# A graph attention kernel: x transposed by the host, loads reordered, first V sums moved ahead of the edge windows

### What does this kernel compute?

```python
def gat_conv(x, src, dst, W, a_src, a_dst, b):
    h = (x @ W).reshape(N, H, C)
    as_n = (h * a_src).sum(-1)
    ad_n = (h * a_dst).sum(-1)
    e = leaky_relu(as_n[src] + ad_n[dst], 0.2)
    p = exp(e - segment_max(e, dst)[dst])
    alpha = p / (segment_sum(p, dst)[dst] + 1e-16)
    return segment_sum(alpha[:, :, None] * h[src], dst).reshape(N, H * C) + b

x1 = relu(x @ W_ah + b_ah)
xs = [relu(gat_conv(x1, src, dst, W_l, a_src_l, a_dst_l, b_l)) for l in range(3)]
node_emb = concatenate(xs, axis=1)
x = layernorm(x + relu(node_emb @ W_out + b_out))
```

### What does the change do?

The host lays x out transposed, feature-major, in the three groups of nodes that x1 uses, and W_ah so that each load is one contiguous run on each partition. The transposes on TensorE and their copies on ScalarE are gone. The first group of x is loaded in three parts; W_ah blocks and the other groups of x are loaded by ScalarE behind x1's outputs. Twelve x1 steps stand ahead of the windows, the first six of them before the transposes that lead to the table. The vectors of layer 0 and two blocks of W are loaded at the very start, and two V blocks are reduced ahead of the windows. The vectors have two buffers, so those of the next layer are loaded during the sums of one. The edge loads of the first three batches now run without V loads between them. Scratch of the window keys moves to other places.

```diff
-X1_HEAD = 6
+X1_HEAD = 12
+V_HEAD = 2
+G0_PARTS = 3
...
-        aB, o = view(R_ROWS, o, KP, (2, D))
+        aB0, o = view(R_ROWS, o, KP, (2, D))
+        aB = [aB0, view(R_HOUT, 0, KP, (2, D))[0]]
...
+            def load_a(l):
+
+                if l >= 2:
+                    sp.wait_ge(S["v_made"], 2 * HEADS * KT * (l - 1))
+                sp.dma_start(aB[l % 2].rearrange("p w f -> p (w f)"),
+                             a_all[l:l + 1].rearrange("l w f -> l (w f)").broadcast_to((KP, 2 * D))).then_inc(a_in[l], 16)
...
+            load_a(0)
+            for k in range(V_HEAD):
+                load_v(0, k)
 
             sp.wait_ge(S["table_sb"], 1)
...
-                if i == 1:
-                    sp.dma_start(aB.rearrange("p w f -> p (w f)"),
-                                 a_all[0:1].rearrange("l w f -> l (w f)").broadcast_to((KP, 2 * D))).then_inc(a_in[0], 16)
-                    for k in range(VSLOTS):
-                        sp.dma_start(Wv[:, k], W_all[0, k * KP:(k + 1) * KP]).then_inc(wv_in[k], 16)
-
-            for k in range(VSLOTS, KT):
-                load_v(0, k)
-            for l in range(1, LAYERS):
-                sp.wait_ge(S["v_made"], 2 * HEADS * KT * l)
-                sp.dma_start(aB.rearrange("p w f -> p (w f)"),
-                             a_all[l:l + 1].rearrange("l w f -> l (w f)").broadcast_to((KP, 2 * D))).then_inc(a_in[l], 16)
-                for k in range(KT):
+                if i == 2:
+                    for k in range(V_HEAD, V_HEAD + VSLOTS):
+                        load_v(0, k)
+                    load_a(1)
+
+            for l in range(LAYERS):
+                for k in range(V_HEAD + VSLOTS if l == 0 else 0, KT):
                     load_v(l, k)
+                    if (l, k) == (1, VSLOTS):
+                        load_a(2)
...
             def load_x(g):
 
                 t0, w = GROUPS[g]
-                for rows in ROWS16:
-                    act.dma_start(xin[rows, t0:t0 + w], x.rearrange("(t p) f -> p t f", p=PT)[rows, t0:t0 + w]
-                                  ).then_inc(x_in[g], 16)
...
-            load_x(0)
+                act.dma_start(xT[g].rearrange("p k n -> p (k n)"),
+                              xT_rows[:, KT * PT * t0:KT * PT * (t0 + w)]).then_inc(x_in[g], 16)
+
             load_w_ah(0)
+            for i in range(G0_PARTS):
+                kk = slice(KT // G0_PARTS * i, KT // G0_PARTS * (i + 1))
+                wide = GROUPS[0][1] * PT
+                act.dma_start(xT[0][:, kk].rearrange("p k n -> p (k n)"),
+                              xT_rows[:, kk.start * wide:kk.stop * wide]).then_inc(x0_in[i], 16)
             load_w_ah(1)
-            load_x(1)
-            load_w_ah(2)
-            load_w_ah(3)
-            load_x(2)
-            load_w_ah(4)
-            load_w_ah(5)
...
+                if i + 2 < KT:
+                    load_w_ah(i + 2)
+                elif i + 2 - KT < len(GROUPS) - 1:
+                    load_x(i + 3 - KT)
...
+            for k in range(V_HEAD):
+                reduce_v(0, k)
             dve.sem_inc(S["more_read"], 1)
...
             for l in range(LAYERS):
-                for k in range(KT):
+                for k in range(V_HEAD if l == 0 else 0, KT):
                     reduce_v(l, k)
...
-            xT_group(0)
-            for s in range(X1_HEAD):
+            for s in range(KT):
+                x1_step(s)
+            pe.wait_ge(S["reach_sb"], 1)
+            for w in range(2):
+                ins = nc.tensor.transpose(bank(2)[0:NW, w * 128:w * 128 + PT], reach[:, w], ident[0:PT, 0:PT])
+            ins.then_inc(S["reachT_ps"], 1)
+            pe.wait_ge(S["ab_sb"], 1)
+            mm(bank(3)[0:1, 0:NW], ab[:, 0:1], ident[0:NW, 0:NW], start=True, stop=True)
+            mm(bank(3)[0:1, NW:2 * NW], ab[:, 2:3], ident[0:NW, 0:NW], start=True, stop=True).then_inc(S["rows_ps"], 1)
+
+            for s in range(KT, X1_HEAD):
                 x1_step(s)
...
+    xT = i["x"].T.reshape(KT, KP, N).transpose(1, 0, 2)
+    xT = np.concatenate([xT[:, :, t * PT:(t + w) * PT].reshape(KP, KT * w * PT) for t, w in GROUPS], axis=1)
...
-        "W_ah": i[p + "W_ah"],
+        "x": i["x"], "xT": xT, "edges": edges,
+        "W_ah": i[p + "W_ah"].reshape(KT, KP, KT, KP).transpose(2, 1, 0, 3).reshape(KT, KP, KT * KP),
```

More of the change, by code:

```diff
@@ L39 @@
 X1_STEPS = KT * len(X1_ORDER)
-XT_AFTER = (-1, 1, 2)
 HALF = D // 2
@@ L69, in x1_upto @@
     return min(X1_HEAD + w + 1, X1_STEPS)
[L72 to L77, removed]
 def x1_whole(m):
-    return x1_use(KT + 2 * m + 1) + 1
+    return KT + 2 * m + 2
 def block_after(b):
@@ L89, in batch_of, with gnn_program @@
     return [i for i, (a, z) in enumerate(BATCHES) if a <= w < z][0]
-def gnn_program(nc, x, edges, W_ah, b_ah, W_all, a_all, b_all, W_out, b_out, out):
+def gnn_program(nc, x, xT_rows, edges, W_ah, b_ah, W_all, a_all, b_all, W_out, b_out, out):
     f32, f32r, f16, bf16 = mybir.dt.float32, mybir.dt.float32r, mybir.dt.float16, mybir.dt.bfloat16
@@ L148, in gnn_program @@
         mask, _ = view(R_MASK, 0, PT, (NT, N), bf16)
[L150 to L159, removed]
+        e_int, o = view(R_CNT, 0, PT, (GP * GE,), i32)
+        e_f, o = view(R_CNT, o, PT, (GP * GE,))
+        lowest, o = view(R_CNT, o, PT, (GP,))
+        highest, o = view(R_CNT, o, PT, (GP,))
+        reaches, o = view(R_CNT, o, PT, (2, NW, GP))
+        win_lo, o = view(R_CNT, o, PT, (NW,))
+        win_hi, o = view(R_CNT, o, PT, (NW,))
+        to_end, o = view(R_CNT, o, PT, (GP,))
+        group_end, o = view(R_CNT, o, PT, (GP,))
+        reach, o = view(R_CNT, o, PT, (2, NW))
         x1T, _ = view(R_X1, 0, KP, (KT, N))
         x1_lo = rounded("x1_lo", "R_X1", 0, (KT, N))
-        xin, _ = view(R_XIN, 0, PT, (NT, D))
         x1_hi = rounded("x1_hi", "R_XIN", 0, (KT, N))
-        xT, o = view(R_W, 4, KP, (KT, N))
+        xT, o = [], 4
+        for g0, w in GROUPS:
+            v, o = view(R_W, o, KP, (KT, w * PT))
+            xT.append(v)
         W_ah_sb = []
@@ L170, in gnn_program @@
             W_ah_sb.append(v)
+        key_t, o = view(R_W, o, KP, (CPW * max(z - a for a, z in BATCHES),))
         stage, o = view(R_ROWS, 0, PT, (NT, RING), f16)
         Wv, o = view(R_ROWS, o, KP, (VSLOTS, D))
-        aB, o = view(R_ROWS, o, KP, (2, D))
+        aB0, o = view(R_ROWS, o, KP, (2, D))
+        aB = [aB0, view(R_HOUT, 0, KP, (2, D))[0]]
         v, o = view(R_ROWS, o, KP, (KT, KP))
         W_ah_sb.append(v)
+        key_j, o = view(R_ROWS, o, KP, (CPW * max(z - a for a, z in BATCHES),))
         ones, o = view(R_EXP, 0, KP, (ONES, BLOCKS * PT * EPR), f16)
@@ L183, in gnn_program @@
         Wa, o = view(R_EXP, o, KP, (2, C), bf16)
-        key_room_more, o = view(R_EXP, o, KP, (4 * CPW,))
-        key_room, _ = view(R_HOUT, 0, KP, (4 * CPW * max(z - a for a, z in BATCHES),))
+        key_e, o = view(R_EXP, o, KP, (2 * CPW * max(z - a for a, z in BATCHES),))
+        key_room = (key_e, key_j, key_t)
+        key_more, o = view(R_EXP, o, KP, (4 * CPW,))
+        key_room_more = (key_more[:, 0:2 * CPW], key_more[:, 2 * CPW:3 * CPW], key_more[:, 3 * CPW:4 * CPW])
         ones_more, o = view(R_W, 0, KP, (BLOCKS * PT * EPR,), f16)
@@ L274, in gnn_program @@
         S = {n: sem(n) for n in names}
+        x0_in = [sem(f"x0_in{i}") for i in range(G0_PARTS)]
         x_in = [sem(f"x_in{g}") for g in range(len(GROUPS))]
@@ L312, in _ @@
             sp.dma_start(b_all_sb[:], b_all).then_inc(S["small_in"], 16)
+            def load_a(l):
[3 more added lines that the diff above has]
+                             a_all[l:l + 1].rearrange("l w f -> l (w f)").broadcast_to((KP, 2 * D))).then_inc(a_in[l], 16)
             def load_v(l, k):
                 i = KT * l + k
-                sp.wait_ge(S["v_made"], 2 * HEADS * (i - VSLOTS + 1))
+                if i >= VSLOTS:
+                    sp.wait_ge(S["v_made"], 2 * HEADS * (i - VSLOTS + 1))
                 sp.dma_start(Wv[:, i % VSLOTS], W_all[l, k * KP:(k + 1) * KP]).then_inc(wv_in[i % VSLOTS], 16)
+            load_a(0)
+            for k in range(V_HEAD):
+                load_v(0, k)
             sp.wait_ge(S["table_sb"], 1)
@@ L505, in _, with load_w_ah @@
         def _(act):
+            def load_w_ah(m):
+                act.dma_start(W_ah_sb[m].rearrange("p k f -> p (k f)"), W_ah[m]).then_inc(wah_in[m], 16)
             def load_x(g):
                 t0, w = GROUPS[g]
-                for rows in ROWS16:
-                    act.dma_start(xin[rows, t0:t0 + w], x.rearrange("(t p) f -> p t f", p=PT)[rows, t0:t0 + w]
-                                  ).then_inc(x_in[g], 16)
-            def load_w_ah(m):
-                act.dma_start(W_ah_sb[m], W_ah.rearrange("(k p) f -> p k f", p=KP)[:, :, m * KP:(m + 1) * KP]
-                              ).then_inc(wah_in[m], 16)
-            load_x(0)
-            load_w_ah(0)
-            load_w_ah(1)
-            load_x(1)
-            load_w_ah(2)
-            load_w_ah(3)
-            load_x(2)
```

(54 more changed lines are left out.)

### What did one profiled run look like?

One profiled execution on the slowest core, in us unless ns is written; L12 is line 12 of the kernel. 1 busy time (PEld: TensorE's weight loads), 2 busy tenths in 40 slices (PEclk: granted clock), 3 DMA queues, 4 the chain that ended last, 5 costly groups with the idle time before them and its releaser, 6 DMA issues. The chain is left out here.

```text
span 1050.8 us, 14537 instructions
## 1 busy us (share of the span) xinstructions
PE 973.0 (93%) x5620; PEld 903.0 (86%) x5620; DVE 760.8 (72%) x1055; ACT 372.9 (35%) x542; POOL 22.0 (2%) x34
## 2 busy tenths in 40 slices
PE   1999993789999998799999999999999999999997
PEld 1677761279999998799999999999999968999996
DVE  2679977574699995999899899898887554423322
ACT  0445441021222211554555646555555381101100
POOL 1000000000000000000100100001001010000000
PEclk9999997789999998899999999999999999999999
DMA  9500035124244434522531624432933144332200
GB/s 192 133 7 5 1 114 189 42 99 129 95 132 153 153 106 135 133 80 84 122 86 39 147 60 108 87 85 74 356 85 111 38 118 161 103 118 80 97 30 30
DMA packets 65346, 108.10 MB, mean 103 GB/s; under 512 B 17219, under 2 KB 49060, under 8 KB 64271
## 3 DMA queue, kind: packets, MB, share of 16 engines
q1 hardware_dynamic: 43700, 66.36, 21.4%
q10 hardware_dynamic: 17547, 22.44, 8.1%
q0 software_dynamic: 4048, 18.60, 7.0%
HBM read 80.31 MB, written 27.08 MB: 102 GB/s over the span
## 5 line engine op out<-in xcount | busy, mean ns | idle before, releaser
L1245 PE MATMUL ps<-R_W 125*125 125x193 f32 x2400 | 399.7, 328 | 8.4 <-DMA R_W<-h_dram 5.7
L1245 PEld LDWEIGHTS ps<-R_W 125*125 125x125 f32 x2400 | 393.1, 188 | 12.0 <-DMA R_W<-h_dram 6.1
L660 ACT ACTIVATE R_W<-R_EXP,s 125x1250 f32<-125x1250 f32 x120 | 161.2, 1344 | 167.6 <-PE ps L1245 116.7
L940 DVE SCALAR_TENSOR_TENSOR R_W<-R_W,R_CNT 125x1250 f32<-125x1250 f32 x120 | 174.4, 1454 | 3.8 <-ACT R_W L660 1.8
L899 DVE CUSTOM_DVE_ANT_0 R_ROWS<-R_MASK,R_ROWS 125x1250 bf16<-125x1250 bf16 x100 | 138.5, 1453 | 0.7 <-ACTq L613 0.7
L1205 PE MATMUL ps<-Wl_hi,x_hi 128*125 128x384 f32 x360 | 123.7, 344 | 0.0
L1205 PE MATMUL ps<-Wl_lo,x_hi 128*125 128x384 f32 x360 | 123.3, 342 | 0.0
L1205 PE MATMUL ps<-Wl_hi,x_lo 128*125 128x384 f32 x360 | 123.1, 342 | 0.0
L1316 PE MATMUL ps<-Wo_hi,xs_hi 128*125 128x384 f32 x324 | 109.6, 338 | 0.3 <-PE ps L1294 0.3
L1316 PE MATMUL ps<-Wo_lo,xs_hi 128*125 128x384 f32 x324 | 109.3, 337 | 0.0
L1316 PE MATMUL ps<-Wo_hi,xs_lo 128*125 128x384 f32 x324 | 109.2, 337 | 0.0
(11 more groups left out here) (146 smaller groups left out, 821.1 us busy)
## 6 DMA issues: line engine op xcount, KB each, us to landing
xs_dram<-R_XIN POOLq DMA_DIRECT2D x18, 625.0 KB, 9.3
h_dram<-R_HOUT ACTq DMA_DIRECT2D x30, 336.0 KB
R_W<-h_dram SPq DMA_DIRECT2D x12, 840.0 KB
R_ROWS<-as_dram SPq DMA_DIRECT2D x12, 625.0 KB, 3.8
R_EXP<-u_dram SPq DMA_DIRECT2D x6, 1250.0 KB, 6.4
R_X<-u_dram SPq DMA_DIRECT2D x6, 1250.0 KB, 5.7
R_ROWS<-in_W_all SPq DMA_DIRECT2D x18, 384.0 KB, 4.4
Wo_sb<-in_W_out POOLq DMA_DIRECT2D x1, 6912.0 KB, 27.9
```

Source lines behind the costliest of these rows:

```text
L660: nc.scalar.activation(prob[r % PSLOTS], expo[:, r % XSLOTS], ACT.Exp, bias=s02[:, r % NT, ds(2 * p + r // NT, 1)]).then_inc(S["exp_done"], 1)
L940: nc.vector.scalar_tensor_tensor(out=prob[r % PSLOTS], in0=prob[r % PSLOTS], scalar=HUGE, in1=cntT[:, r % NT], op0=ALU.min, op1=ALU.mult). ...
L1245: ins = mm(ps[0:PT, o:o + HW], prob[r % PSLOTS][:, t * PT:(t + 1) * PT], hB[:, q, j], start=(j == 0 and t % 2 == 0), stop=(j == NT - 1), s ...
```

### How fast was the old version?

| | before |
|---|---|
| time, median of 3 | 1054.61 us |
| the profiled execution's own time | 1052.47 us |
| its span | 1050.8 us |
| TensorE busy (PE) | 973.0 us, 93% |
| VectorE busy (DVE) | 760.8 us, 72% |
| ScalarE busy (ACT) | 372.9 us, 35% |
| mean granted TensorE clock | 0.977 of full speed |

### What was expected?

TensorE's front was taken to be set by VectorE's chain of edge columns, window slots and V sums. Savings of 2.5 + 5.5 + 14 = 22 us, perhaps 1 us more from the clock, gave 1031 us, range 1025 to 1039.

### Faster or slower?

New time over old: 0.9735, so faster.

The kernel after the change takes 1026.22 us (median of four runs, 1024.96 to 1026.92), the kernel before 1054.32 us in the same comparison: 28.1 us less, a ratio of 0.9735 (95% interval 0.9723 to 0.9748). The profiled execution's span went from 1050.8 to 1023.3 us at the same mean granted clock of 0.977.

The account below looks back on a forecast made before the run.

Parts of the forecast that it names:

- start: VectorE's wait for the first edge columns: slots begin earlier, but edge-load spacing takes most back; 2.5 us of gain kept.
- windows: VectorE's 50 window slots: both waits for TensorE's transposes of later x groups, 2.07 and 3.40 us, go; 5.5 us.
- V sums: VectorE's sums behind the windows: two blocks move ahead and the second buffer closes gaps, 16 us, less 2 given back: 14.
- What sets the end: Front of the last chain: TensorE stands 26.2 us before the first score product, waiting for VectorE's V sums after the windows.
- The clock: TensorE's granted clock, 0.70 from 160 to 200 us, falls less in the shorter gap: perhaps 1 us more.
- The other side: Early a and V loads hold up x, table and edges; slots start 15 us later, V loads stall: 1060 us; slower given 0.02.

### Why was the prediction right, and which terms were off?

The prediction was 1031 us, range 1025 to 1039, chance of faster 0.95; measured were 1026.22 us. The forecast sum was 22 us, and 28.1 came, so the time lies near the lower end of the range. All three terms were too small: start 2.5 for 3.1 us, windows 5.5 for 7.4, V sums 14 for 16.6; the last 1.0 us lies behind the scores and in the spread between executions (the spans differ by 27.5 us).

- **What sets the end.** It was said that TensorE, busy for 93% of the time, only waits in front for VectorE, and that the sum has to be taken along VectorE's edge columns, windows and V sums. This held. The reason named first, a last chain on the page that is nearly all TensorE, carries nothing for the front: that chain covers 22% of the span, from its end back. The forecast rests on TensorE's wait of 26.2 us before the first score product, and that was the right row. The first score product moved by 27.1 us (191.7 to 164.6) and the span by 27.5. With the second vector buffer taken away and TensorE's work untouched, the kernel took 1040.15 us, 13.9 more than 1026.22.
- **The main cause** is the shorter stage of the V sums, 53.9 us behind the windows before and 37.3 after: 16.6 of the 27.1 us. The second vector buffer closed two gaps (11.5 us before, 12.5 us when it was taken away again), and two of the 18 blocks moved into idle time ahead of the windows; without them the kernel took 1031.33 us, 5.1 more. Here the size was off: 14 us were forecast, because 2 us were given back for loads without a pause and the 1.8 us wait was kept. VectorE's one wait was 1.3 us, so the loads kept up (3.6 us from issue to landing at the median).
- **The windows.** 5.5 us were forecast from the two waits for TensorE's transposes. These went, but the stage shrank by 7.4 us. By the traces, 1.5 of the missing 1.9 us belong to the x1 steps: with six ahead of the windows instead of twelve, the windows took 1.5 us longer, in the fifth batch alone, as fewer of the 250-column steps fell into them. The times (1027.76 and 1026.22 us) have ranges that overlap. The prediction had not priced this move at all.
- **The start.** It was said that the windows begin much earlier but that the spacing of the edge loads takes most of it back, and leaves 2.5 us. The windows' first columns were read 9.6 us earlier (21.10 us), and 3.1 us were left at the third batch. The arrival of the third batch was estimated at about 47 us and came at 46.46, but partly by luck, as two sizes were off in opposite directions: the edge loads were taken to be 1.4 us apart, which is the length of a row divided by its count, when they start 1.52 us apart; the table was to come a few us later, and the first edge load was issued only 1.0 us later (17.48 instead of 16.52 us). That the issues bind was shown by putting the three W loads and the vectors' load between the second and third batch: the third was read 1.9 us later and the kernel took 1029.18 us. The reason given for the earlier start, that less is queued ahead, was the smaller part of it: with all x and W_ah loads issued at once at the start, the first columns were read at 24.45 us, so that of the 9.6 us only 3.3 went, and the kernel took 1025.61 us, no more than with the loads in order of need. What had changed for these loads is the length of their runs: 6.20 MB in 1584 packets instead of 6041. The Trainium skill says under "DMA: Bandwidth & Descriptors", in "Why small descriptors are slow (HBM only)", that each packet and descriptor carries a fixed overhead. The traces agree in direction: the packets' time for these bytes halved, from 520 to 261 us of an engine. How much of that is this overhead, no run here separates.
- **The clock.** 1 us was held possible from a clock that falls less. Nothing came: the granted clock was 0.80 to 0.85 from 140 to 180 us, higher than the 0.64 to 0.77 from 160 to 200 us before, but the stage from scores to h took 22.2 us after and 22.0 before.
- **The other side.** The danger named was that the early vector and V loads hold up x and with it the windows. In the kernel after they did not: without the two early V blocks and their loads, the first columns were read at 21.03 us, with them at 21.10. In the kernel before, where x is loaded node-major and transposed on TensorE, they did: with the second vector buffer, the two V blocks and the new order of SyncE's loads put into it, and the key scratch moved as in the change, the third batch was read 4.9 us later, and the kernel took 1043.18 us, only 11.0 us less, though its V sums shrank by 15.5 us. So the x part (layout, ScalarE's loads, no transposes, twelve x1 steps ahead) is worth 17.0 us beside it. Its own stages, start and windows, show 10.5 us between before and after; the rest is for the most part that it takes this penalty away.

What stays open: how the 17.0 us of the x part split between the layout in long runs and the transposes that went. No kernel had the one without the other. The traces place 8.0 us at the third batch (54.46 and 46.46 us) and 7.4 us in the windows behind it, where two waits for the transposes, 5.5 us, went.

### What carries over to other kernels?

Take the sum along the engine that ends the wait, not along the busiest: here 28 us came out of a kernel whose busiest engine was at 93%, and 60 transposes, 10.5 us, were all that was taken from that engine's work. Look for a single buffer at the seam of two loops, whose reload waits for the last use: two such seams cost 12.5 us. Have the host lay out what is loaded first in long runs per partition; here it halved the packets' time, let the issuing engine finish at 7.15 instead of 25.23 us, and beside it the order of the loads was worth nothing. What it is worth by itself in the kernel's time was not measured. Take the spacing of repeated instructions from their starts, not from the length of a merged row.

### What did the runs show of the hardware?

- An engine that issues loads can stand still in the issues themselves. Before the change two x loads took ScalarE 8.66 us to issue, and its first copy came behind its issues, at 26.56 us. With the same 6.20 MB in long runs, 1584 packets instead of 6041, no issue row of ScalarE took over 1.68 us, and the last ended at 7.15 us. The 16 DMA engines were busy in both stretches, and moved 223 to 242 GB/s from 3 to 38 us before the change and 393 GB/s from 3 to 22 us with the long runs. So it is the number of packets that differs, not whether the engines were busy; the traces do not show how full a queue was.
- SyncE's edge loads of 8 KB, each with its place read from a table, start 1.52 us apart, whether the DMA engines are busy or nearly idle: the first eight before the change, with busy engines, are 1.53 us apart, and so are the first eight after it. The issue itself takes 0.38 to 0.42 us of that; the rest goes to the loop's other instructions, of which the read of the place is the longest (0.27 us), and the gaps between them. The Trainium skill, in "Perfetto Trace Analysis", section "What "DMA-bound" means", names an issuing engine's track that is solid with DMA slices as one thing a kernel can be bound on. Here SyncE bound the start with slices of about 0.4 us in each 1.52 us, from 17.48 to 43.67 us, while the DMA engines moved 8 GB/s or less in most of that stretch.
- In 26.4 us of idle time the granted clock fell to 0.50 of full speed, which is 1.2 GHz, from 160 to 180 us of the kernel with one vector buffer. It cost little: the stage from scores to h was 23.0 us there, 22.2 us after an idle time of 12.8 us, and 22.0 us in the kernel before after 26.2 us.
